# One layer of a language tower on one core: queries and keys turned by transposing DMAs instead of by TensorE

### Which function is being tuned?

```python
h = tok(x)                                   # (1, 2048, 256)
xn = layernorm(h)
q, k, v = ((xn @ W).reshape(B, T, 16, 64) for W in (Wq, Wk, Wv))
q, k = rmsnorm(q, q_w), rmsnorm(k, k_w)      # over the 64 of a head
gate = softplus(einsum('bthd,hd->bht', k, u_n) / 8)
scores = q @ k^T / 8 - dist * omega * gate   # causal
h = h + (softmax(scores) @ v) @ Wproj
h = h + ffn(layernorm(h))
```

### What does the change do?

Queries and keys of a tile are turned by one transposing DMA each, issued by SyncE, from QT and KT straight into STQ and STK. TensorE's transposes and both evacuations are gone. The mean-square root and its reciprocal are computed for queries and keys separately, and queries are scaled as soon as theirs is there. The values are projected in one run of 12 matmuls. The last tile is turned by SyncE between the loads of the first attention operands.

```diff
 # SyncE
+            def turn_q(t, r, n):
+                e.wait_ge(q_high, t + 1)
+                e.wait_ge(q_low, t + 1)
+                if r == 0:
+                    at_least(e, q_stored, n * 16)
+                e.dma_start_transpose(STQ[:, :, P * r:P * (r + 1)], QT[:, r, :, :].rearrange("p h d -> p (h d)")).then_inc(stq_filled[r], 16)
+            def turn_k(t, r, n):
...
+                e.dma_start_transpose(STK[:, :, P * r:P * (r + 1)], KT[:, r, :, :].rearrange("p h d -> p (h d)")).then_inc(stk_filled[r], 16)
             def stage_q(n):
-                e.wait_ge(stq_filled, n * 4 + 4)
+                for r in range(2):
+                    e.wait_ge(stq_filled[r], 16 * (n + 1))
                 e.dma_start(qT_d[...], STQ[:, :, :]).then_inc(q_stored, 16)
...
             for t in range(NT - 1):
-                store(t, t % 2, t // 2)
+                r, n = t % 2, t // 2
+                store(t, r)
+                turn_q(t, r, n)
+                turn_k(t, r, n)
+                if r == 1:
+                    stage_q(n)
+                    stage_k(n)
...
             for c in range(NA // TPB):
+                if c == NA // TPB - 1:
+                    turn_q(NT - 1, 1, NT // 2 - 1)
+                    turn_k(NT - 1, 1, NT // 2 - 1)
                 load_b(0, c)
                 load_kv(0, c)
 # ScalarE
-            def evac_q(t, r, n, k):
...
             def keys_high(t, r):
                 e.wait_ge(kw_ready, t + 1)
+                at_least(e, stk_filled[r], 16 * (t // 2))
...
+                e.wait_ge(redq_done, t + 1)
+                a.activation(sr[:, 0:H], ms[:, 0:H], ACT.Sqrt, ...).then_inc(srq_ready, 1)
...
-                a.activation(sr[:, :], ms[:, :], ACT.Sqrt, ...).then_inc(sr_ready, 1)
+                a.activation(sr[:, H:], ms[:, H:], ACT.Sqrt, ...).then_inc(srk_ready, 1)
...
                 e.wait_ge(qn_ready, t + 1)
+                at_least(e, stq_filled[r], 16 * n)
 # TensorE
-                    first_queries(t - 1, 1 - r)
-                    at_least(e, v_copied, t)
-                    project(VB, 2, r, (0,))
-                    e.wait_ge(g_read, t + 1)
-                    if not last_t:
-                        e.wait_ge(xl_ready, t + 2)
-                    transposes(QT, 1 - r, 1, trq_done)
-                    project(VB, 2, r, (1,)).then_inc(v_done, 1)
-                    keys(t - 1, 1 - r)
+                    project(VB, 2, r, (0, 1)).then_inc(v_done, 1)
...
-            lead(0, LEAD_RING)
-            e.wait_ge(stk_filled, 2 * NT - 2)
-            first_queries(NT - 1, 1)
-            transposes(QT, 1, 1, trq_done)
-            lead(LEAD_RING, 2 * LEAD_RING)
-            keys(NT - 1, 1)
-            lead(2 * LEAD_RING, MAX_END[1] + 2)
+            lead(0, MAX_END[1] + 2)
 # VectorE
-            def evac_k(t, r, n):
...
+                e.wait_ge(srq_ready, t + 1)
+                ch.inc(v.reciprocal(rr[:, 0:H], sr[:, 0:H]))
                 if not last:
                     xt_low(t + 2, 1 - r)
+                ch.wait(e)
+                scaled(QN, QB, 0, qn_ready)
+                e.wait_ge(srk_ready, t + 1)
+                ch.inc(v.reciprocal(rr[:, H:], sr[:, H:]))
...
+                at_least(e, kw_ready, t)
+                scaled(KN, KB, 1, kn_ready)
```

More of the change, by code:

```diff
@@ L272, in tower @@
         q_done, k_done, v_done, g_done = sem("q_done"), sem("k_done"), sem("v_done"), sem("g_done")
-        sqq_ready, sqk_ready, redq_done, redk_done, sr_ready = (sem(n) for n in ("sqq_ready", "sqk_ready", "redq_done", "redk_done", "sr_ready"))
+        sqq_ready, sqk_ready, redq_done, redk_done, srq_ready, srk_ready = (sem(n) for n in ("sqq_ready", "sqk_ready", "redq_done", "redk_done", "srq_ready", "srk_ready"))
         qn_ready, kn_ready, kw_ready = sem("qn_ready"), sem("kn_ready"), sem("kw_ready")
         q_high, q_low, k_high, k_low = sem("q_high"), sem("q_low"), sem("k_high"), sem("k_low")
-        trq_done, trk_done, stq_filled, stk_filled = sem("trq_done"), sem("trk_done"), sem("stq_filled"), sem("stk_filled")
+        stq_filled, stk_filled = ([sem(f"{n}_filled{i}") for i in range(2)] for n in ("stq", "stk"))
         v_copied, g_read, gl_ready = sem("v_copied"), sem("g_read"), sem("gl_ready")
@@ L485, in _, with store @@
             e.dma_start(wp, wproj.rearrange("(a p) n -> p a n", p=P)).then_inc(ld_wp, 16)
[L487 to L490, removed]
+            def store(t, r):
                 e.wait_ge(v_copied, t + 1)
                 e.dma_start(v_d[P * t:P * (t + 1), :], VS[:, r, :]).then_inc(v_stored[r], 16)
-                if staged:
-                    stage_k(n - 1)
+            def turn_q(t, r, n):
[5 more added lines that the diff above has]
+            def turn_k(t, r, n):
+                e.wait_ge(k_high, t + 1)
+                e.wait_ge(k_low, t + 1)
+                if r == 0:
+                    at_least(e, k_stored, n * 16)
+                e.dma_start_transpose(STK[:, :, P * r:P * (r + 1)], KT[:, r, :, :].rearrange("p h d -> p (h d)")).then_inc(stk_filled[r], 16)
             def stage_q(n):
-                e.wait_ge(stq_filled, n * 4 + 4)
+                for r in range(2):
+                    e.wait_ge(stq_filled[r], 16 * (n + 1))
                 e.dma_start(qT_d[:, :, bass.ds(n * (2 * P), 2 * P)].rearrange("h r t -> r h t"), STQ[:, :, :]).then_inc(q_stored, 16)
             def stage_k(n):
-                e.wait_ge(stk_filled, n * 4 + 4)
+                for r in range(2):
+                    e.wait_ge(stk_filled[r], 16 * (n + 1))
                 e.dma_start(kT_d[:, :, bass.ds(n * (2 * P), 2 * P)].rearrange("h r t -> r h t"), STK[:, :, :]).then_inc(k_stored, 16)
@@ L550, in _ @@
             rows_of(0, 0, ahead, ld_a1_ahead)
-            store(NT - 1, (NT - 1) % 2, (NT - 1) // 2)
+            store(NT - 1, 1)
             e.wait_ge(v_done, NT)
@@ L911, in step @@
                 near_end = t >= NT - 2
-                n_before = n - 1 if r == 0 else n
                 if not first:
@@ L917, in step @@
                 a.activation(SQ[:, 0:H, :].rearrange("p h d -> p (h d)"), QB.rearrange("p a n -> p (a n)"), ACT.Square).then_inc(sqq_ready, 1)
+                e.wait_ge(redq_done, t + 1)
+                a.activation(sr[:, 0:H], ms[:, 0:H], ACT.Sqrt, bias=eps_t[:, 0:1], scale=1.0 / D).then_inc(srq_ready, 1)
                 e.wait_ge(k_done, t + 1)
@@ L926, in step @@
                     a.activation(XH[:, 1 - r, :, :].rearrange("p a n -> p (a n)"), bank(TA)[:, C:2 * C], ACT.Copy).then_inc(xh_ready, 1)
-                if not first:
-                    evac_q(t - 1, 1 - r, n_before, 0)
                 e.wait_ge(redk_done, t + 1)
-                a.activation(sr[:, :], ms[:, :], ACT.Sqrt, bias=eps_t[:, 0:1], scale=1.0 / D).then_inc(sr_ready, 1)
+                a.activation(sr[:, H:], ms[:, H:], ACT.Sqrt, bias=eps_t[:, 0:1], scale=1.0 / D).then_inc(srk_ready, 1)
                 if not near_end:
@@ L933, in step @@
                     a.activation(ls[:, r, :], mv[:, r, 1:2], ACT.Sqrt, bias=eps_t[:, 0:1]).then_inc(ln_sqrt, 1)
-                if not first:
-                    evac_q(t - 1, 1 - r, n_before, 1)
                 e.wait_ge(qn_ready, t + 1)
+                at_least(e, stq_filled[r], 16 * n)
                 a.activation(QT[:, r, :, D:P], QN[:, :, :], ACT.Copy).then_inc(q_high, 1)
@@ L964, in _ @@
             keys_high(NT - 1, 1)
-            evac_q(NT - 1, 1, NT // 2 - 1, 0)
-            evac_q(NT - 1, 1, NT // 2 - 1, 1)
             softplus(1)
@@ L1167, in keep_busy @@
                     pe.matmul(dst, w[:, 0:P], w, start=True, stop=True)
[L1169 to L1185, removed]
             def key_rows(ts, tb):
@@ L1207, in step @@
                     e.wait_ge(cp_ready, 1)
-                    e.wait_ge(stk_filled, t * 2 - 2)
                     key_rows(range(0, 8), TB)
@@ L1215, in step @@
                     e.wait_ge(w_split, 7)
-                at_least(e, stk_filled, t * 2 - 2)
+                at_least(e, g_read, t)
                 for k, (half, xs, n) in enumerate(((0, XH, 2), (1, XH, 2), (0, XL, 1), (1, XL, 1))):
@@ L1225, in step @@
                 if not first:
+                    at_least(e, v_copied, t)
                     if last_t:
                         e.wait_ge(ct_copied, 2)
-                    first_queries(t - 1, 1 - r)
-                    at_least(e, v_copied, t)
-                    project(VB, 2, r, (0,))
-                    e.wait_ge(g_read, t + 1)
-                    if not last_t:
-                        e.wait_ge(xl_ready, t + 2)
-                    transposes(QT, 1 - r, 1, trq_done)
-                    project(VB, 2, r, (1,)).then_inc(v_done, 1)
-                    keys(t - 1, 1 - r)
+                    project(VB, 2, r, (0, 1)).then_inc(v_done, 1)
             e.wait_ge(consts, 3)
@@ L1340, in _ @@
             e.wait_ge(v_copied, NT)
-            lead(0, LEAD_RING)
-            e.wait_ge(stk_filled, 2 * NT - 2)
-            first_queries(NT - 1, 1)
```

(30 more changed lines are left out.)

### What did one profiled run look like?

One profiled execution on the slowest core, in us unless ns is written; L12 is line 12 of the kernel. 1 busy time (PEld: TensorE's weight loads), 2 busy tenths in 40 slices (PEclk: granted clock), 3 DMA queues, 4 the chain that ended last, 5 costly groups with the idle time before them and its releaser, 6 DMA issues.

```text
span 1012.7 us, 21208 instructions
## 1 busy us (share of the span) xinstructions
PE 963.5 (95%) x7730; PEld 586.6 (58%) x7730; DVE 852.6 (84%) x1691; ACT 682.5 (67%) x1160; POOL 595.6 (59%) x566
## 2 busy tenths in 40 slices
PE   3999999968999999999999999999999999999995
PEld 2778777744445445445544555544544545797663
DVE  6788889888889789789799799888898978684776
ACT  4577777744666666766666666666666677687894
POOL 5888897643654754755755646665565477322343
PEclk9999999987999999999999999999999999999998
DMA  4244445495014112302402401402401200100002
GB/s 170 79 156 136 136 142 159 155 251 149 17 43 117 34 43 84 66 22 64 107 22 64 103 27 43 112 17 64 112 17 43 80 1 1 25 1 1 1 1 84
DMA packets 89871, 74.63 MB, mean 74 GB/s; under 512 B 7319, under 2 KB 85127, under 8 KB 89767
## 3 DMA queue, kind: packets, MB, share of 16 engines
q1 hardware_dynamic: 87655, 69.07, 24.2%
q0 software_dynamic: 1536, 2.11, 0.9%
q10 hardware_dynamic: 576, 2.10, 0.6%
HBM read 46.64 MB, written 27.61 MB: 73 GB/s over the span
## 4 chain that ended last, share of the span: by engine, by line
PE 64%; DVE 12%; issue 10%; POOL 9%; ACT 3%; DMA 2%; SPq 1%; POOLq 0%; ACTq 0%; DVEq 0%
PE PS L1272 19%; PE PS L1253 10%; PE PS L1307 9%; PE PS L1312 9%; PE PS L1398 5%; DVE acc L462 3%; PE PS L1373 3%; DVE mxp L1614 3%; PE PS L1284 3%; POOL KT L756 2%; DVE PS L1611 2%; PE PS L1384 2%; POOL E L648 1%; POOL E L641 1%; POOL E L642 1%
## 5 line engine op out<-in xcount | busy, mean ns | idle before, releaser
L1014 ACT ACTIVATE PB<-PS,bts 128x512 f32<-128x512 f32 (+3 forms) x640 | 382.0, 621 | 169.5 <-PE PS L1312 157.4
L462 POOL TENSOR_TENSOR acc<-acc,PB 128x512 f32<-128x512 f32 (+3 forms) x304 | 331.2, 1101 | 146.9 <-ACT PB L1014 142.3
L1614 DVE TENSOR_REDUCE mxp<-PS 128x1 f32<-128x512 f32 x384 | 257.4, 685 | 68.5 <-PE PS L1253 68.4
L1272 PE MATMUL PS<-PB,V 128*64 128x512 f32 (+3 forms) x1280 | 288.9, 529 | 0.0
L1253 PE MATMUL PS<-A,BM 128*64 128x512 f16 (+3 forms) x1280 | 228.4, 357 | 9.7 <-DVE mxp L1614 4.9
L1307 PE MATMUL PS<-B,A 128*64 128x512 f16 (+3 forms) x1280 | 229.4, 349 | 1.3 <-DVE mxp L1614 1.0
L1312 PE MATMUL PS<-B,A 128*64 128x512 f16 (+3 forms) x1280 | 229.3, 348 | 0.0
L462 DVE TENSOR_TENSOR acc<-acc,PB 128x512 f32<-128x512 f32 (+1 forms) x208 | 174.6, 839 | 5.4 <-ACT PB L1014 5.1
L1307 PEld LDWEIGHTS PS<-B,A 128*64 128x64 f16 x1280 | 78.5, 110 | 93.2 <-issue 54.6
L1611 DVE CUSTOM_DVE_ANT_0 PS<-PS,mask_m 128x128 f32<-128x128 f32 (+3 forms) x256 | 123.6, 493 | 2.0 <-PE PS L1253 1.9
L1312 PEld LDWEIGHTS PS<-B,A 128*64 128x64 f16 x1280 | 77.3, 111 | 69.6 <-issue 40.5
(11 more groups left out here) (223 smaller groups left out, 1401.5 us busy)
## 6 DMA issues: line engine op xcount, KB each, us to landing
v_d<-VS SPq DMA_DIRECT2D x16, 512.0 KB, 3.2
qT_d<-STQ SPq DMA_DIRECT2D x8, 1024.0 KB, 5.7
kT_d<-STK SPq DMA_DIRECT2D x8, 1024.0 KB, 7.3
B<-qT_d SPq DMA_DIRECT2D x32, 256.0 KB, 4.4
A<-kT_d SPq DMA_DIRECT2D x32, 256.0 KB, 2.8
V<-v_d SPq DMA_DIRECT2D x32, 256.0 KB, 3.4
BM<-qT_d SPq DMA_DIRECT2D x32, 128.0 KB, 4.9
B<-qT_d SPq DMA_DIRECT2D x32, 128.0 KB, 3.6
```

The source lines that it names most:

```text
L462: eng.tensor_tensor(dst, dst, src, ALU.add).then_inc(added(iv, k, hd)[0], 1)
L1014: a.activation(PB[:, unit % P_RING, c0:], s_bank(unit)[:, c0:], ACT.Exp, bias=bts[:, par, hd, s_:s_ + 1], scale=0.125).then_inc(exp_done, 1)
L1272: last = pe.matmul(o_bank(b)[rows, c0:], V[:, j, rows], PB[:, (2 * k + hd) % P_RING, c0:], start=j == 0, stop=j == block_tiles(b) - 1)
L1614: v.tensor_reduce(to, src, AX.X, ALU.max).then_inc(mx_read, 1)
```

### What were the times without the change?

| what | value |
|---|---|
| median of 3 runs | 1013.93 us (1013.82 to 1014.66) |
| profiled execution, its own time | 1014.39 us |
| its span in the trace | 1012.7 us |
| TensorE busy over the span | 963.5 us (95%) |
| VectorE / ScalarE / GpSimd busy | 852.6 / 682.5 / 595.6 us |
| granted TensorE clock, mean | 0.988 |

### Did it help?

New time over old: 1.0152, so slower.

| what | before | after |
|---|---|---|
| median | 1013.88 us | 1028.91 us (1027.75 to 1029.63) |
| ratio, 95% interval | | 1.0152 (1.014 to 1.0165) |
| profiled execution, its span | 1012.7 us | 1026.8 us |
| ScalarE's copy of the values (VS) of tile 2, of tile 14, of tile 15 starts at | 61.2, 197.0, 210.1 us | 65.3, 204.9, 220.3 us |
| so a tile, mean of the 12 from tile 2 to tile 14 | 11.32 us | 11.63 us |

The change made the kernel 15.0 us slower. By the start times, 4.1 us are lost up to tile 2, 3.7 us over the next twelve tiles, 2.4 us in tile 15, and 6.5 us between that tile and the first exponential; 2.6 us come back by the end of the span.

The account below looks back on a forecast made before the run. The prediction took the engines as the limit of the projection stage, about 10.2 us a tile. From 1014 us it took 16 for the tiles, added 4 at the stage's end and took 1 for the lead-in: 1001 us, range 988 to 1065.

Parts of the forecast that it names:

- TensorE as the limit of a tile: Projection stage: TensorE, fullest at about 11.0 us a tile, falls to 8.7; GpSimd's 9.7 becomes longest; 16 us saved.
- the separate roots: Projection tiles: the second root and reciprocal give back about 0.3 us each on ScalarE and VectorE.
- The ring of DMAs: SyncE's queue: four transposes a pair and the stores' wait, about 6.5 us, fit 22.6 us if each transpose stays under 4.0.
- The strongest way to slower: SyncE's queue: a transposing DMA takes 6 us, not 3; ring 30.5 us a pair, time near 1070; slower overall 0.42.
- The stage's end: First keys' loads wait behind turning tile 14, last store behind tile 15: about 4 us lost; lead-in returns about 1.

### Why was the prediction wrong?

The prediction was 1001 us, range 988 to 1065, faster with chance 0.53; the kernel takes 1028.9 us. Its reading of what each engine is relieved of was right, and relief was not what the stage needed. That the time lies inside the range is luck: its upper part was there for a slower ring of DMAs, which did not occur.

**The step that failed: TensorE as the limit of a tile.** It took the busiest engine (38.93 of 40 us) for the limit, removed 2.6 us a tile from it and let the next busiest, GpSimd, bind at about 10 us: 16 us saved. The waits of the engines for each other had no term of their own in it. Measured, a tile went from 11.32 to 11.63 us. Before, the tile was also held by a ring through three engines: scaled keys (VectorE), their product KW (GpSimd), its f16 copy KT (ScalarE), the square of the next queries behind it in ScalarE's order, the sums, root and scaling on VectorE. The waits of the kernel before show it, 60 to 188 us (busy, mean ns | idle before, released by):

```profile
L751 POOL TENSOR_TENSOR KW<-KN,wqk 128x1024 f32<-128x1024 f32 x12 | 28.8, 2403 | 18.5 <-DVE KN L1593 14.2 <-issue 4.3
...
L1569 DVE TENSOR_REDUCE ms<-SQ 128x16 f32<-128x1024 f32 x11 | 13.4, 1220 | 11.0 <-ACT SQ L917 11.0
...
L907 ACT ACTIVATE KT<-KW 128x1024 f16<-128x1024 f32 x11 | 11.6, 1056 | 14.8 <-POOL KW L751 14.8
```

Each of the three waits 1.0 to 1.4 us a tile for the one before it in the ring. TensorE stood in it too, but with less: the square of the keys waited 4.5 us for it in all, 0.5 us at most in a tile. This suggests that its transposes filled time in which it would otherwise have waited for that ring, and the runs bear it out. With the transposes and the evacuations gone, one root as before, and the transposing DMAs left out from the third tile on (4 KB copies in their place), a tile took 11.99 us, not 10. With the copy KT moved behind the square, on top of the layer-norm statistics moved ahead of the scalings, the steady tile fell from 11.84 to 10.76 us and the kernel from 1.0153 to 1.0041 of the time before.

**The change made its own ring longer.** The prediction priced the separate roots at 0.3 us on two engines. In order on ScalarE, the root of queries waits 1.29 us for VectorE's sums and holds back the square of keys, for which VectorE then waits 1.29 us; and the statistics behind the scaled keys hold ScalarE for 3.05 us. That ring is 11.66 us. Putting the single root back does not help (1028.0 us, a tile 12.00 us), since the ring through KW then holds the tile: without the evacuation of keys, VectorE's subtraction starts just ahead of KW, which takes 3.29 us instead of 2.40. That gives tiles of 11.8 us; every second one takes about 12.3, as the square of the keys waits 0.5 to 0.7 us for TensorE, which runs at half its clock (granted 0.50) after a wait of about 2.6 us. In the kernel before TensorE had no such wait.

**The ring of DMAs: right.** It held that a transposing DMA stays under 4.0 us of the queue and that the tiles do not wait for it. SyncE was occupied 3.6 us (queries) and 2.0 us (keys), medians, and in three pairs of kernels, with the DMAs and with 4 KB copies in their place, the tile was the same: 11.63 and 11.63, 12.00 and 11.99, 11.06 and 11.08 us. The strongest way to slower that it named did not happen; the one that did was not among its rivals.

**The stage's end: right in kind, mis-sized.** The forecast was 4 us lost, as the turning of tiles 14 and 15 stands in SyncE's queue ahead of the first keys' load and the last store, and 1 us returned. Leaving the DMAs out gives 8.7 to 9.0 us by the medians of the three pairs: the last two transposes of queries occupied the queue for 5.3 and 6.6 us, not about 3. From the store of the values of tile 14 to the first keys' load it was 2.6 us before, is 10.1 us, and is 6.7 us without the DMAs, since the load then still stands behind keys that are not made yet; what these 4 us of waiting in order cost the whole was not measured.

**The main cause of the 15 us, then,** is twofold. The transposing DMAs cost 8 to 9 us at the end of the stage: without them the kernel took 1020.2 us (1.0073 of the time before, against 1.0152). The other 7.4 us (1020.2 against 1012.8) are left from a projection stage that became longer instead of shorter: in that kernel tile 15 is 10.1 us late (220.2 against 210.1 us), 3.9 us of it up to tile 2, 3.7 over the next twelve tiles and 2.4 in tile 15, and part is made up later. The twelve tiles did not shorten because ScalarE and VectorE work through them in one in-order ring of 11.66 us. What stays open: that moving KT in the kernel before would help it too was not tried; the single run of the values' matmuls was not tried alone; and the loss up to tile 2 was not taken apart. It is not there with one root (tile 2 at 61.3 us, before 61.2), nor with separate roots, early statistics and KT moved (61.3 us).

### What carries over to other kernels?

A nearly full engine need not be the only limit: look whether other engines' waits name each other round in a circle, and if so add up that ring before crediting any relief. Then ask what stands in an in-order engine's queue between the release of one step of the ring and its next step; here moving one copy there gave 11 us, and taking all transposes off TensorE gave none. Work moved to a DMA queue is paid where that queue is the chain, at the end of a stage, even if it costs nothing in the middle; and what waits in an in-order queue holds back all behind it.

### What did the runs show of the hardware?

- A DMA share near 1 was no bound. It was 0.97 at a tile of 11.63 us and 1.07 at one of 11.06 us, with 235 and 250 GB/s; left out, the DMAs gave no time in the tiles.
- A transposing DMA of 512 KB landed 5.4 us (queries) and 4.5 us (keys) after its issue, medians, and kept SyncE for 1.3 to 6.6 us, against 0.3 us for a plain store of 512 KB (values, at 130.3 us of the kernel before).
- GpSimd's KW took 2.40 us when it started ahead of VectorE's subtraction, which then took 2.46 us, and 3.29 us when the subtraction started 0.17 us ahead of it and took 1.21. The Trainium skill ("SBUF — State Buffer", section "SBUF: two separate sides") says that VectorE, with two inputs in SBUF, and a GpSimd instruction that reads SBUF share a port pair as a lock, and that whichever starts first keeps it for its whole instruction; these four durations agree.
- After its wait for the scaled queries, TensorE was granted half its clock in part of the tiles (0.50, which is 1.2 of 2.4 GHz, from 122.2 to 124.4 us of the changed kernel, after a wait of 2.50 us): 512 columns took 0.63 us instead of 0.39. It did not follow every such wait: behind one of 2.50 us at 85.3 us the granted clock stayed 1.00. In the changed kernel a tile without such a stretch was as long (11.65 us), so this did not set its time. With one root put back it did in part: the tiles with such a stretch took about 12.3 us, the others 11.8.
